# Rounding the ternary weights with a scalar-tensor-tensor that takes its magic number from a PSUM column

**Profiler page.** One profiled execution on the slowest core, in us unless ns is written; L12 is line 12 of the kernel. 1 busy time (PEld: TensorE's weight loads), 2 busy tenths in 40 slices (PEclk: granted clock), 3 DMA queues, 4 the chain that ended last, 5 costly groups with the idle time before them and its releaser, 6 DMA issues.

```text
span 716.0 us, 8124 instructions
## 1 busy us (share of the span) xinstructions
PE 512.1 (72%) x2562; PEld 314.2 (44%) x2562; DVE 605.9 (85%) x839; ACT 515.4 (72%) x971; POOL 625.4 (87%) x300
## 2 busy tenths in 40 slices
PE   9787889556451758787575668578686876758897
PEld 3243434223441435555353435345453544445554
DVE  7679778977999898988868888999889889888865
ACT  5844866159867868868677777898788797677653
POOL 1499999979999999999999999988998899988431
PEclk9999999969556998999785979899999998989999
DMA  4695875258950000037310000027510000000001
GB/s 169 217 402 209 305 293 211 89 181 333 413 238 15 6 29 2 29 125 266 125 61 19 31 0 16 1 82 250 197 70 6 15 2 16 0 16 16 1 16 44
DMA packets 23930, 80.78 MB, mean 113 GB/s; under 512 B 2432, under 2 KB 4608, under 8 KB 20816
## 3 DMA queue, kind: packets, MB, share of 16 engines
q1 hardware_dynamic: 23888, 80.27, 30.7%
HBM read 72.53 MB, written 7.73 MB: 112 GB/s over the span
## 4 chain that ended last, share of the span: by engine, by line
DVE 29%; ACT 21%; PE 21%; POOL 13%; issue 11%; DMA 3%; SPq 1%; DVEq 0%; ACTq 0%; POOLq 0%
DVE hh L738 7%; ACT da L708 5%; DVE hh L735 4%; POOL hh L686 4%; POOL hh L757 4%; PE bank_y L787 3%; PE bank_a L936 3%; PE bank_t L1080 3%; DMA wq<-x 2%; PE bank_b L942 2%; POOL hh L680 2%; POOL hh L752 2%; ACT room L1091 2%; DVE sm L640 2%; ACT room L977 2%
## 5 line engine op out<-in xcount | busy, mean ns | idle before, releaser
L738 DVE TENSOR_TENSOR_SCAN hh<-da,hh 128x1024 f32<-128x1024 f32 x96 | 217.5, 2277 | 6.7 <-POOL hh L686 3.5
L787 PE MATMUL bank_y<-ident,hh 128*128 128x128 f32 x1024 | 146.4, 293 | 25.0 <-POOL hh L757 19.3
L757 POOL TENSOR_TENSOR hh<-hh,cc 128x1024 f32<-128x1024 f32 x64 | 160.3, 2505 | 2.4 <-DVE hh L738 2.4
L787 PEld LDWEIGHTS bank_y<-ident,hh 128*128 128x128 f32 x1024 | 130.0, 152 | 54.9 <-POOL hh L757 27.9
L752 POOL TENSOR_TENSOR hh<-hh,cc 128x1024 f32<-128x1024 f32 x64 | 151.3, 2364 | 3.1 <-ACT hl L721 2.0
L686 POOL TENSOR_TENSOR hh<-pair,bb 128x1024 f32<-128x1024 f32 x30 | 71.6, 2388 | 26.0 <-DMA bb<-xd_scratch 25.8
L735 DVE TENSOR_TENSOR_SCAN hh<-da,hl,hh 128x256 f32<-128x256 f32 x128 | 85.0, 728 | 0.0
L680 POOL TENSOR_TENSOR hh<-wq,bb 128x1024 f32<-128x1024 f32 x32 | 75.6, 2361 | 10.7 <-PE bank_y L787 10.7
L686 POOL TENSOR_TENSOR hh<-wq,bb 128x1024 f32<-128x1024 f32 x32 | 76.6, 2395 | 3.4 <-PE bank_y L787 3.4
L680 POOL TENSOR_TENSOR hh<-pair,bb 128x1024 f32<-128x1024 f32 x32 | 75.6, 2363 | 3.4 <-PE bank_y L787 3.4
L302 PE MATMUL bank_b<-room 128*128 128x512 f32 x96 | 47.4, 640 | 24.8 <-DVE wq L406 23.2
(11 more groups left out here) (250 smaller groups left out, 1046.5 us busy)
## 6 DMA issues: line engine op xcount, KB each, us to landing
bb<-xd_scratch SPq DMA_DIRECT2D x32, 512.0 KB, 5.2
cc<-xd_scratch SPq DMA_DIRECT2D x32, 512.0 KB, 7.7
wq<-weights SPq DMA_DIRECT2D x12, 1024.0 KB, 6.5
stage<-weights SPq DMA_DIRECT2D x8, 1024.0 KB, 6.7
xin<-x SPq DMA_DIRECT2D x4, 1024.0 KB, 5.5
room<-weights SPq DMA_DIRECT2D x4, 1024.0 KB, 9.8
u_scratch<-wq SPq DMA_DIRECT2D x6, 512.0 KB, 3.4
wq<-x SPq DMA_DIRECT2D x2, 1024.0 KB, 18.5
```

What stands on the lines that cost most here:

```text
L738: ins = v.tensor_tensor_scan(h, flat(dbank[k % 2]), h, 0.0, ALU.mult, ALU.add)
L757: ins = g_.tensor_tensor(hh[k % NH][:, :, :], hh[k % NH][:, :, :], cc[:, s * GN:(s + 1) * GN, :], ALU.mult)
L787: mm = pe.matmul(bank_y[:, (first + c) * P:(first + c + 1) * P], flat(hh[k % NH])[:, at:at + P], ident[:, :], start=False, stop=(s == STEP ...
```

**Timings so far.**

| | before |
|---|---|
| time, median of 3 runs | 718.51 us |
| the profiled execution's own time | 717.76 us |
| its span | 716.0 us |
| VectorE (DVE) busy | 605.9 us (85%) |
| GpSimd (POOL) busy | 625.4 us (87%) |
| ScalarE (ACT) busy | 515.4 us (72%) |
| TensorE (PE) busy | 512.1 us (72%) |
| multiply by C, not split, on GpSimd (L757) | 64 of them, mean 2505 ns |
| scan over 1024 columns (L738) | 96 of them, mean 2277 ns |

**Computes.**

```python
def weight_quant(w):
    scale = 1.0 / jnp.clip(jnp.mean(jnp.abs(w)), EPS, None)
    return jnp.clip(jnp.round(w * scale), -1, 1) / scale

def bitlinear(x, w):
    xn = rmsnorm(x)
    return jnp.einsum('bsi,oi->bso', activation_quant(xn), weight_quant(w))
...
def step(state, inp):                       # selective scan, d_inner 512, d_state 16
    d, b, c, u = inp
    dA = jnp.exp(d[..., None] * A)
    state = state * dA + (d * u)[..., None] * b[:, None, :]
    return (state, jnp.einsum('bdn,bn->bd', state, c))
...
x = x + tanh(g_xattn) * scan_branch(ctx, layernorm(x), ...)
x = x + tanh(g_ffn) * bitlinear(silu(bitlinear(xn, w1)) * bitlinear(xn, w2), w3)   # xn = layernorm(x)
```

**Modification.** The twelve roundings become scalar-tensor-tensors: weight times 1/mean plus a number that is read, broadcast along the columns, from column 0 of a PSUM buffer of the scan. That column now holds the magic number 12582912 instead of 0; the scan's initial state 0 is multiplied by it. Column 0 of the buffer's second half stays 0. Each rounding waits in addition until the exponential of step k+4 is done. The gated mean `g3d`, a scalar-tensor-tensor on one column, becomes a tensor-scalar with two scalar operands.

```diff
-            WV.did(v.scalar_tensor_tensor(out=g3d, in0=wmean[:, 2:3], scalar=1.0 / 127.0, in1=gates[:, 1:2],
-                                          op0=ALU.mult, op1=ALU.mult))
+            WV.did(v.tensor_scalar(g3d, wmean[:, 2:3], gates[:, 1:2], 1.0 / 127.0, ALU.mult, ALU.mult))
             v.wait_ge(*WV.now())
 
-        def weight_round(v, i):
+        def weight_round(v, i, k):
             s = stage[round_stage(i)]
             v.wait_ge(*d_stage[round_stage(i)].of(("round", i)))
-            WV.did(v.tensor_scalar(s, s, winv[:, i // 4:i // 4 + 1], MAGIC, ALU.mult, ALU.add), ("round", i))
+            v.wait_ge(s_exp, k + 1)
+            WV.did(v.scalar_tensor_tensor(out=s, in0=s, scalar=winv[:, i // 4:i // 4 + 1],
+                                          in1=dbank[k % 2][:, 0, 0:1].to_broadcast([P, WC]),
+                                          op0=ALU.mult, op1=ALU.add), ("round", i))
@@
-                v.memset(dbank[0][:, :, 0:1], 0.0)
-                PV.did(v.memset(dbank[1][:, :, 0:1], 0.0), "zeros")
+                for bank in dbank:
+                    v.memset(bank[:, 0, 0:1], MAGIC)
+                    PV.did(v.memset(bank[:, 1, 0:1], 0.0), "zeros")
@@
-                            weight_round(v, i)
+                            weight_round(v, i, k + LEAD)
```

**Estimate beforehand.** The prediction took GpSimd to bound the kernel where the change acts: 5.2 + 9.5 = 14.7 us to gain, 3 us taken off, so 718.5 - 12 = 706.5 us, with a range from 701.5 to 712.5 us.

**Outcome.** Faster: a run takes 1.6% less time than it did.

The changed kernel takes 707.14 us, the median of four runs (705.44 to 707.32), against 718.48 us; the ratio is 0.9838, with an interval of 0.9821 to 0.9855. The profiled execution took 705.44 us, with a span of 703.7 us. It is the shortest of the four, so the spans differ by a little more (12.3 us) than the medians (11.3 us).

What follows compares the result with a forecast made beforehand.

Steps and rivals of the forecast that it cites:

- The sum for GpSimd: GpSimd from 129 to 226 us: 5.2 us of idle time plus 9.5 us in lengthened products, 14.7 us to gain.
- two separate prices: About 5 us for making the one-column instruction a tensor-scalar; 9.5 us for fourteen GpSimd products no longer lengthened by roundings.
- all in SBUF: The one-column scalar-tensor-tensor, operands all in SBUF, stands 14.55 us until GpSimd runs out of buffers; a tensor-scalar should not.
- The deduction: From 129 to 226 us, 3 us off GpSimd's gain: VectorE has barely less work, and roundings wait for exponentials.
- The second reason given: In the same stretch, roundings also wait for ScalarE's exponentials; part of the 3 us taken off.
- The rounding's size: VectorE's 2048-column rounding reading PSUM: 2.3 us estimated, against a mean of 2.06 us before; VectorE pays some 3 us.
- Kept to the end: Behind the changed stretch GpSimd stays nearly full, so the rest of the gain, 12 us, is expected to be kept.

**Why the prediction was right, and which of its steps was not.**

**The time and the sum held.** Forecast were 706.5 us and a gain of 12; measured were 707.14 us and a gain of 11.3. The sum for GpSimd was 5.2 us of idle time and 9.5 us in longer products, 14.7 us. Set beside itself in both traces, the same GpSimd product moves from 1.1 us later (141.67 and 142.77 us) to 13.7 us earlier (224.04 and 210.37 us), 14.8 us. That the two agree so well is partly luck. The longer products were worth about 11.2 us: the 9.5 us were counted on the products by C alone, and two products by B were stretched too (3.36 and 3.43 us). In return GpSimd gave back 1.6 us in this stretch and 3.5 us behind it, some 5 us, where 3 us were taken off. The two errors, of about 2 us each, cancel.

**The main cause.** GpSimd's products set the pace from 129 to 226 us, with VectorE close behind, and some of VectorE's instructions hold GpSimd up in two ways: one of them stands until GpSimd has run out of work (14.55 us, after which GpSimd had 5.2 us of idle time), and the others make a product wait (3.3 instead of 2.35 us). That GpSimd sets the pace is shown by a forced gap of 2.4 us in its stream: it made the standing instruction 13.2 us shorter and let VectorE finish the stretch 4.4 us earlier, but GpSimd was only 1.4 us ahead there, and the profiled span became 1.3 us shorter.

The idle time has two parts. GpSimd waited 2.4 us for the scan behind the standing instruction, and 2.8 us for TensorE's sums: TensorE had been idle for 12.2 us without VectorE's result, and eight matmuls that take 3.67 us at a granted clock of 1.00 took 5.55 us at 0.66. The prediction's 5.2 us hold both without naming the second.

The change makes both forms of contention go away in this stretch: the rounding reads its second operand from PSUM and takes 2.32 us beside a GpSimd that is busy for 31.00 of 31 us. With the same operation and the magic number read from SBUF, the kernel took 730.3 us, its first rounding 18.27 us. So it is the place of the operand, not the operation; that kernel ran once, but the difference of 23 us is far above the spread of the others.

The Trainium skill's page "SBUF — State Buffer", section "Who interferes with whom", has the classes: a VectorE instruction with two SBUF inputs, or in a 2-port mode, contends with GpSimd, and one with at most one SBUF input outside these modes does not. The traces agree: the contending ones took 12.92 to 18.27 us at worst, the roundings with the PSUM column 2.32 us each. The same section lets issue order decide, with the pair held for the whole instruction. Here the measurement decides: the instruction that started at 129.47 us was passed by six products, from 130.16 to 141.67 us.

**The step that failed: two separate prices.** The prediction put 5 us on the one-column instruction and 9.5 us on the roundings, as if each could be had alone. With the one-column instruction alone made a tensor-scalar, the kernel took 721.3 us (ratio 1.0055): the first rounding stood instead, for 17.21 us, and GpSimd lost 9.9 us, 6.5 us of them waiting for TensorE. With the roundings alone moved to PSUM it took 722.2 us (ratio 1.0060): the instruction still stood for 14.57 us, and GpSimd waited 21.7 us: 6.9 us for TensorE, which had been idle for 13.3 us and then ran at a granted clock of 0.54, and later for sums held up by VectorE, which was late and had longer roundings. The halves lose 3.4 and 4.4 us; both together gain 11.3 us. The prediction read the standing as a trait of that instruction ("all in SBUF"), where it belongs to whichever contending instruction comes first behind GpSimd's unbroken stream.

**The deduction.** 3 us were taken off because VectorE has nearly as much work as GpSimd. 1.6 us were given back at 200 us, and 3.5 us between two products that started at 221.90 and 227.88 us, where GpSimd waits for the sums on TensorE, and TensorE for a product on VectorE (10.0 us). VectorE's part of this chain had moved by only 10.8 us (that product starts at 221.70 instead of 232.49 us). With roundings of half length (the other half of the weights left unrounded), the second of these products started 5.4 us earlier and both waits were gone, so VectorE is the cause. The second reason given, waiting for exponentials, didn't occur: VectorE had 0.0 us of idle time in front of its roundings.

**The rounding's size.** 2.3 us were estimated from 681 ns for 512 columns; 2.32 us were measured. The old form took 1.25 us when nothing was in its way. The Trainium skill's page "VectorE: DVE Perf Modes", section "The perf-mode tier table (the rule you actually need)", has 1227 ns for a float32 tensor-scalar of 2048 elements in SBUF; the trace's shortest, 1253 ns, agrees within about 2%.

**Kept to the end.** The lead was 10.2 us at 228 us and 10.6 us at 633 us.

**What stays open.** Why one instruction is passed by six products and the roundings that follow it wait for less than one. A lead of released products doesn't explain it: with 9 us of useless reductions ahead of it on VectorE, the instruction was passed by a product that had been released only 2.95 us before that product started, and stood for 3.87 us (the kernel took 714.0 us). A gap does matter: with one of 2.4 us in GpSimd's stream, ended 10 us ahead, it waited 1.35 us, to the next boundary, and with the gap 27 us ahead it stood for 14.55 us again. Yet in the kernel before, roundings got in up to 62 us after the last gap, with other contention between. What the chip does inside was not seen.

**What to carry to other kernels.**

Where GpSimd streams without a gap and sets the pace, look in the trace for any VectorE instruction with two operands in SBUF, or a wide tensor-scalar between SBUF tiles; one column was enough for the former. A duration of many times the usual that ends with GpSimd's idle time is its mark. Take out all of them in the stretch at once, since taking out one hands the wait to the next. A constant operand can be moved to a PSUM column that some other computation multiplies by zero. Follow what the standing engine feeds as well: here half of GpSimd's idle time was a wait for TensorE, which had been starved and came back at a lower clock. Price such a fix as a group, and check that VectorE, which pays for slower forms, doesn't become the bound.

**What the runs showed of the hardware that was not expected.**

- The standing doesn't depend on size or kind: one column of a scalar-tensor-tensor stood for 14.55 us, 2048 columns of a tensor-scalar for 17.21 us, of a scalar-tensor-tensor for 18.27 us, a tensor-tensor of 512 columns for 12.92 us (in one of the longer executions of the kernel with half-length roundings). One column of a tensor-scalar took 0.20 us while GpSimd was busy. Each of the standing ones got through only when GpSimd had nothing released.
- Behind a standing VectorE instruction TensorE was idle for 12.2 to 14.4 us, and the same eight matmuls then took 5.55 to 6.72 us at a granted clock of 0.66 to 0.54, against 3.67 us at 1.00 after 0.5 us of idle time.
- 9 us of useless reductions ahead of it made the kernel faster (ratio 0.9936), and so did a forced gap of 2.4 us in GpSimd's stream, although GpSimd is the busiest engine (0.9955).
- A float32 scalar-tensor-tensor with a column of PSUM broadcast over 2048 elements takes 2.32 us, as long as one with both operands in SBUF and nothing in its way (2.32 us).
